# Two-layer attention block: the second half's maxima are turned into rows in the first step of the unit that uses them

**Profile.** The page is one execution under the profiler, slowest core; times in us unless marked ns, Lnnn a source line. Parts: engine busy times, 40 slices in busy tenths (PEclk is TensorE's granted clock), DMA queues, the critical chain, the costliest instruction groups (busy, mean ns, idle before and its releaser), DMA issues. The chain is left out here.

```text
span 1001.3 us, 17810 instructions
## 1 busy us (share of the span) xinstructions
PE 886.2 (89%) x5079; PEld 467.0 (47%) x5084; DVE 741.7 (74%) x1807; ACT 481.3 (48%) x706; POOL 326.2 (33%) x476
## 2 busy tenths in 40 slices
PE   5998999999999977879889479999999999588895
PEld 3665433334443453636546223333334334467775
DVE  6739898989986657373458888898988875567664
ACT  2540666666666533122123415666666666265442
POOL 1349142221222105444614511221122223034355
PEclk9995899999999999899999757999999999899998
DMA  8494542355500061000001533101111000000001
GB/s 299 120 205 54 66 55 41 36 64 64 64 0 2 1 226 42 1 0 1 0 1 40 118 79 42 33 18 34 42 40 40 1 1 1 1 0 1 22 22 43
DMA packets 43863, 48.06 MB, mean 48 GB/s; under 512 B 8096, under 2 KB 37920, under 8 KB 43552
## 3 DMA queue, kind: packets, MB, share of 16 engines
q1 hardware_dynamic: 43808, 47.35, 22.6%
HBM read 34.61 MB, written 12.32 MB: 47 GB/s over the span
## 5 line engine op out<-in xcount | busy, mean ns | idle before, releaser
L935 ACT ACTIVATE shared<-ps 128x1024 f32<-128x1024 f32 (+3 forms) x384 | 297.3, 811 | 170.3 <-PE ps L629 167.6
L613 PE MATMUL ps<-ks_a,qs_a 96*128 96x512 bf16 (+3 forms) x768 | 230.6, 353 | 20.7 <-ACT vall_a L921 9.8
L1139 DVE TENSOR_REDUCE mraw<-ps 128x1 f32<-128x512 f32 (+2 forms) x352 | 228.0, 681 | 26.8 <-PE ps L618 17.9
L1463 POOL TENSOR_SCALAR_AFFINE_SELECT shared<-shared 128x256 f32<-128x256 f32 x256 | 102.9, 408 | 393.2 <-ACT shared L935 390.0
L629 PE MATMUL ps<-qs_a,ks_a 99*128 99x512 bf16 (+3 forms) x768 | 181.0, 329 | 4.8 <-DVEq L1078 3.5
L647 PE MATMUL ps<-shared,vbuf 128*32 128x512 f32 (+3 forms) x1536 | 163.2, 498 | 1.4 <-POOL shared L1463 0.5
L613 PEld LDWEIGHTS ps<-ks_a,qs_a 96*128 96x128 bf16 x768 | 71.0, 102 | 192.0 <-DVE mraw L1139 88.6
L1136 DVE CUSTOM_DVE_ANT_0 ps<-ps,causal 128x384 f32<-128x384 f32 (+1 forms) x256 | 152.5, 652 | 5.8 <-PE ps L613 4.2
L712 PE MATMUL ps<-hT,qs_a 128*128 128x512 f32 x192 | 92.5, 632 | 14.6 <-DVE shared L1320 14.4
L629 PEld LDWEIGHTS ps<-qs_a,ks_a 99*128 99x128 bf16 x768 | 64.3, 98 | 71.3 <-ACT shared L935 43.0
L716 PE MATMUL ps<-hp,gu1r 128*128 128x512 f32 x256 | 65.3, 412 | 14.4 <-DVE qs_a L1372 7.3
(11 more groups left out here) (152 smaller groups left out, 1156.0 us busy)
## 6 DMA issues: line engine op xcount, KB each, us to landing
qs_a<-q_parts SPq DMA_DIRECT2D x96, 128.0 KB, 3.8
ks_a<-k_parts SPq DMA_DIRECT2D x48, 128.0 KB, 5.9
q_parts<-shared SPq DMA_DIRECT2D x16, 192.0 KB, 2.8
q_parts<-attn_a SPq DMA_DIRECT2D x16, 192.0 KB, 2.8
xres<-in_x SPq DMA_DIRECT2D x4, 512.0 KB, 8.6
ks_a<-in_guT SPq DMA_DIRECT2D x1, 2048.0 KB, 11.5
out<-xres SPq DMA_DIRECT2D x4, 512.0 KB, 3.0
shared<-in_wmod SPq DMA_DIRECT2D x1, 1536.0 KB, 14.9
```

What stands on the lines that cost most here:

```text
L613: mm = pe.matmul(ps[:, bank, n * j:n * (j + 1)], qs[0:M_ROW, slot, half, h, P * q:P * (q + 1)], ks[0:M_ROW, slot, 0 if L else h, at:at + n ...
L935: act.activation(prob[:, k % RING, 2 * pair:2 * pair + 2, 0:TILE - off], ps[:, 4 + 2 * pair:6 + 2 * pair, 0:TILE - off], ACT.Exp).then_inc ...
L1139: dve.tensor_reduce(mraw[:, int(kind == "tail"), heads[0]:heads[-1] + 1, half * KT + q], ps[:, bank, 0:m * len(heads)].rearrange("p (h k) ...
L1463: pool.affine_select(out=v, in_=v, compare_op=ALU.is_ge, fill=0.0, base=0, pattern=[[0, 2], [1, P]], channel_multiplier=-1).then_inc(s["dg ...
```

**Starting point.**

| what | before |
|---|---|
| time, median of 3 runs | 1003.87 us (1002.75 to 1004.81) |
| the profiled execution | 1003.02 us, span 1001.3 us |
| TensorE (PE) busy | 886.2 us, 89% |
| VectorE (DVE) busy | 741.7 us, 74% |
| ScalarE (ACT) busy | 481.3 us, 48% |
| GpSimd (POOL) busy | 326.2 us, 33% |
| 193.80 to 224.40 us, one unit: PE, DVE, ACT, POOL busy | 29.90, 27.55, 19.55, 7.21 us of 30.60 |

**Computes.**

```python
scores = jnp.einsum('bqhd,bkhd->bhqk', q / scale, k)
scores = jnp.where(causal_mask[None, None], scores, NEG)
attn = jax.nn.softmax(scores, axis=-1)
out = jnp.einsum('bhqk,bkhd->bqhd', attn, v).reshape(b, s, HIDDEN)
return out @ w_out
```

**Patch.** The turn of half 1 is taken off the end of the list of tasks. It becomes a bank use of its own, `("turn", 1)`, which stands third in step 0 of the unit whose maxima it turns (first where that step has no max tasks, in the last unit). VectorE does the copy and the four parts of the split there in one piece. The waits on counts are shifted accordingly, and the number of bank uses of a unit stays 42.

```diff
@@ max_tasks
-    return first + second[:4] + [("turn", 0)] + second[4:] + [("turn", 1)]
+    return first + second[:4] + [("turn", 0)] + second[4:]
...
+TURN_AT_TASK = TASKS.index(("turn", 0))
+LAST_TURN_AT = 2
@@ bank_uses
-        upto = min(NTASK - 1, -(-(NTASK + 1) * sum(width[:k + 1]) // sum(width)))
+        upto = min(NTASK, -(-(NTASK + 2) * sum(width[:k + 1]) // sum(width)))
...
-        if k == NSTEP - 1 and not last:
-            uses.append(NTASK - 1)
+        if k == 0:
+            uses.insert(min(LAST_TURN_AT, len(uses)), ("turn", 1))
@@
-USES = NTASK + QH
+USES = NTASK + 1 + QH
@@ TensorE, attend
                             if isinstance(what, int):
                                 use_bank(L, unit + 1, (slot + 1) % SLOTS, before, n, what)
+                            elif what[0] == "turn":
+                                use_bank(L, unit, slot, before, n, what)
@@ VectorE
+            def row_in(s, bank, half):
+
+                dve.tensor_copy(mrow[:, half, 0, :], ps[0:GROUP * KT, bank, 0:P]).then_inc(s["mx_red"], 1)
+
+            def last_turn(L, unit, before, n):
+
+                s = S[L]
+                dve.wait_ge(s["mx_mm"], before + n + 1)
+                row_in(s, ring_bank(before, n), QH - 1)
+                dve.wait_ge(s["mx_red"], before + n + 1)
+                for j in range(4):
+                    row_part(s, unit, QH - 1, j)
@@ VectorE, attend
                         if isinstance(what, int):
                             max_task(L, unit + 1, before, n, what)
+                        elif what[0] == "turn":
+                            last_turn(L, unit, before, n)
```

More of the change, by code:

```diff
@@ L116 @@
 LAST_OF_HALF = [max(i for i, t in enumerate(TASKS) if t[0] != "turn" and t[1] == h) for h in range(QH)]
-TURN_OF_HALF = [i for i, t in enumerate(TASKS) if t[0] == "turn"]
+TURN_AT_TASK = TASKS.index(("turn", 0))
+LAST_TURN_AT = 2
 PV_LAG = 2
@@ L163, in ring_bank @@
     return 1 + ((before if isinstance(before, int) else NTASK - 1) + n) % BANKS
-assert (NTASK - 1) % BANKS == 0
+assert USES % BANKS == 0
 MC = [5, 6]
@@ L534, in turn @@
                     else:
-                        pe.wait_ge(s["mx_red"], uses_before(UNITS - 1))
+                        pe.wait_ge(s["mx_red"], uses_before(UNITS - 1) + 1)
                 elif n >= 1:
@@ L592, in use_bank @@
                     mm = max_task(L, unit, slot, TASKS[what], bank)
+                elif what[0] == "turn":
+                    mm = max_task(L, unit, slot, what, bank)
                 else:
@@ L681, in attend @@
                         values(L, unit, k)
-                    use_bank(L, unit, slot, before, QH, ("out", 1))
+                    use_bank(L, unit, slot, before, 1 + QH, ("out", 1))
             def out_project(L, n):
@@ L1127, in max_task @@
                 if what[0] == "turn":
-                    dve.tensor_copy(mrow[:, what[1], 0, :], ps[0:GROUP * KT, bank, 0:P]).then_inc(s["mx_red"], 1)
+                    row_in(s, bank, what[1])
                 else:
@@ L1143, in max_task @@
                         negate(s, unit, half, before + n + 1)
[L1145 to L1153, removed]
+                if i in range(TURN_AT_TASK, TURN_AT_TASK + 4):
+                    if i == TURN_AT_TASK:
+                        dve.wait_ge(s["mx_red"], before + n + 1)
+                    row_part(s, unit, 0, i - TURN_AT_TASK)
+            def row_in(s, bank, half):
[4 more added lines that the diff above has]
+                row_in(s, ring_bank(before, n), QH - 1)
+                dve.wait_ge(s["mx_red"], before + n + 1)
+                for j in range(4):
+                    row_part(s, unit, QH - 1, j)
             def negate(s, unit, half, reduced):
@@ L1218, in attend @@
                 if last:
-                    divide(L, unit, 1, before, QH)
+                    divide(L, unit, 1, before, 1 + QH)
             for L in range(2):
```

**After the run.** Run time went up by 0.84%.

The kernel after the change takes 1012.01 us (median of 4 runs, 1011.9 to 1012.83) against 1003.88 us before: a ratio of 1.0084, 95% interval 1.0068 to 1.0100, or 8.1 us more. The profiled execution of after took 1011.98 us, with a span of 1010.2 us against 1001.3.

A forecast was written before the change was run, and what follows sets the result against it. The prediction took VectorE to set the pace in the attention units, with TensorE nearly as full. It added 14 us (15 over 14 units, some 0.6 back) to 1003.9 and predicted 1017 us, range 1007 to 1024.

The forecast's parts named there:

- VectorE as the pace of the units: In the attention units VectorE sets the pace: TensorE's loads for the max tasks wait 38.9 us for a bank.
- a filling of the hole: At the unit boundary, the turn's 1.87 us fill a hole that TensorE's own order leaves on VectorE.
- 1.87: VectorE's turn at the unit boundary takes 1.87 us, still to be done after the first two max tasks.
- 0.3: The next unit's first maximum starts about 0.3 us earlier, as TensorE loses only the 0.28 us transposition ahead of it.
- the 0.24 us ahead of that maximum: Before the next unit's first maximum, VectorE waits 0.24 us for TensorE.
- the 0.2 to 0.5 us that later waits were to give back: Behind the boundary, later waits for TensorE may take back 0.2 to 0.5 us; the net sum uses 0.4.
- 1.1: Net loss per unit: 1.87 - 0.3 - 0.4, some 1.1 us.
- multiplied by 14: The net loss applies to the seven non-last units of each layer, 14 times: 15 us.
- the 0.6 us to come back in the last units: In the two last units, where no maxima are taken, some 0.6 us come back in all.
- The wait at step 4: Second-half rows reach the scores about 3 us later, which could make TensorE wait at step 4; expected to just fit.
- The strongest way to the other side: TensorE catches up at the boundary; waits of 0.37 and 0.24 us vanish 14 times, 8.5 us, giving 995.4; faster: chance 0.13.

**Why the prediction was right, and where its steps were off.**

The prediction said 1017 us, slower, within 1007 to 1024; the kernel went from 1003.88 to 1012.01 us. Direction, mechanism and range held. The size did not: 8.1 us more were measured where the sum had about 14.

**The main cause.** The turn is the work that makes a half's negated maxima into rows, and a unit is one batch and four heads. At a boundary of two units TensorE first makes the values of step 9 and the first scores, and only then the next unit's first max product. VectorE has finished its maxima by then and has a hole. Before the change it turned the second half's maxima into rows in that hole. After it, VectorE waits 1.77 us with nothing to do, and does 1.52 us of the turn between two maxima, where TensorE waits for the banks (it is idle for 0.87 us behind it). A steady unit, one behind the first two of layer 0 or the first of layer 1, takes 31.39 us instead of 30.60. This was shown with one cut in both kernels: with three of the turn's four splitting operations left out, the kernel without the change took 1002.54 us (ratio 0.9994, 0.9982 to 1.0007), no gain, while the kernel with it fell from 1012.01 to 994.01 us. The work was free where it stood. Where it was put, the cut shortened it by 0.98 us a unit and the unit by 0.88.

**VectorE as the pace of the units.** The prediction said that VectorE sets the pace of the units, as TensorE's loads wait 38.9 us for it. Behind the first maxima of a unit it holds: there 0.98 us less work bought 0.88 us. At the boundary it did not hold: in the kernel without the change a cut of 0.9 us of VectorE's work bought 0.04 us a unit. The prediction had called the turn a filling of the hole and so was not misled; whoever goes by the 38.9 us alone would be.

**The terms of the sum.** Three were mis-sized. The turn costs 1.52 us in line and not 1.87: in its old place the first cast came 0.24 us behind the copy and took 0.47 us, in line it follows after 0.13 us and takes 0.22. The first maximum comes 0.74 us sooner after the negation and not 0.3: besides the transposition TensorE no longer waits for the negation, which makes 0.41 with it, and before, the first maximum started 0.33 us later than its product allowed, 0.98 us behind the start of that product, where it is 0.65 us with the change and also in the old order with the three operations left out. So the 0.24 us ahead of that maximum, which the prediction read as a wait for TensorE, do not fit a late product. The turn ended at 195.83 us, when the product was ready; why another 0.24 us passed is not shown. And the 0.2 to 0.5 us that later waits were to give back are not there: -0.74 + 1.52 is 0.78, and the measured difference is 0.79 us a unit in layer 1. Together this is 0.8 us a unit where the prediction had 1.1. Its own addition does not close either: 15 less 0.6 us, taken as 14, on 1003.9 is 1018 us and not 1017.

**The count of units.** The prediction multiplied by 14. Only eleven units behave like this and add 8.55 us. The first unit of each layer goes the other way, by 1.9 and 1.4 us, since the turn left the stretch ahead of step 0: in layer 0 VectorE's last modulation operations come 1.74 us sooner, and in layer 1 TensorE no longer waits 1.69 us for the negation before it starts. The prediction did not see this. The second unit of layer 0 adds 3.3 us. That these two just cancel is luck; by it the total is near that of the eleven steady units alone. For the 0.6 us to come back in the last units, 0.58 us were measured from the last negation of layer 0 to the first of layer 1, and 0.05 behind the last one of layer 1. That this fits is no proof: the same stretch between the layers gave back 1.9 us in the pair with GpSimd's products moved, and 1.1 in the pair with the cut.

**A collision that the prediction did not see.** In the second unit of layer 0 the moved turn meets the four products by which GpSimd folds the gates into the output weights, 5.0 us in all. Two of VectorE's operations took 1.25 and 1.17 us instead of 0.27 and 0.22, TensorE was idle for 2.97 us, and its granted clock was 0.50 from 140 to 142 us. With the products moved into the first unit, the second took 31.68 us instead of 35.19, and in the kernel before, 30.55 instead of 31.88; so the collision's share of the change's loss is 3.51 - 1.33 = 2.2 us.

**The wait at step 4.** The prediction expected the second half's rows to arrive about 3 us later and to just fit. They leave 5.09 us after the negation instead of 2.80, so 2.3 us later, and fit: no instruction waits for them. With the turn put three bank uses later still, the kernel took 1012.13 us, and a steady unit 31.38 us.

**The strongest way to the other side** was that TensorE would catch up and have products ready when the negation ends. It did not: VectorE waited 1.77 us there. Its order is full up to that point, and it does not get ahead by the removal of a 0.28 us transposition.

**What to carry to other kernels.**

Before moving small work on one engine, look at what the *other* engine does around it. A gap that one fixed order leaves at every boundary is a cheap place: here three operations cost nothing there that could be measured. Behind the first items of the next round they cost nearly their whole length. The test is a cut of the work in both places, as busy shares and total waits did not tell the free place from the dear one. Count first and last rounds apart, and see what a moved chain of small operations will meet on GpSimd.

**What the runs showed of the hardware.**

Small VectorE operations between SBUF tensors (16 x 128) took 0.22 to 0.28 us alone. While GpSimd made its four products of 1.25 us, the first one to meet them took 0.36 to 1.22 us, until about the end of the product under way, and those behind it 1.17 to 1.27 us each. Maxima read from PSUM at the same time were not stretched: two took 1.29 us together. The Trainium skill, "SBUF — State Buffer", section "SBUF: two separate sides", calls the pair of ports that the two engines share an exclusive lock, held for a whole instruction, which VectorE needs in a two-port mode or with two SBUF inputs. The trace agrees: each of the operations behind the first lasted about one GpSimd product, and the maxima, with their input in PSUM, did not wait.

TensorE's granted clock stayed at 1.00 after an idle time of 0.89 us. With the change it fell to 0.50 (1.2 GHz) behind an idle time of 2.97 us, and was 0.50 from 140 to 142 us, though the engine was busy again from 137.48 us on. With the turn last in step 0 it fell behind an idle time of 1.98 us, and was 0.50 from 142 to 144 us. With the turn first it fell within an idle time of 3.45 us: that ended at 136.44 us, and the clock was 0.50 from 135 us on. The Trainium skill, "TensorE: Matmul & The Clock Gate", section "HAM oscillation — how this bites in real kernels", describes such a fall behind waits for a DMA of some 3 to 5 us. The trace agrees that a wait comes ahead of the fall, but shows it behind shorter ones too, of 1.98 and 2.97 us.

A stall can cost more than its own length. Before the change GpSimd's products stretched VectorE's work by some 2.0 us, TensorE was idle for 0.74 us, the clock stayed at 1.00, and they made that unit 1.3 us longer. With the change they stretched it by 1.9 us and made the unit 3.5 us longer, with the idle time of 2.97 us and the fall of the clock.
